# The last unit's results: rows scattered to token order tile by tile, instead of gathered by slot

## What was changed

For the last unit alone, the gather is replaced. A list in memory, `id_rows`, tells for each slot whose row stands there: it is filled with an out-of-range number by one plain store, then GpSimd scatters the places of the tokens into it by slot (`scatter_ids`, 8 indirect transfers of 128 four-byte numbers, a wait after four), behind the row scatter of the last unit; SyncE loads the list into `whose`. As each of the last unit's tiles is evicted, GpSimd scatters its rows by that list to `y_to`, which is in token order (`rows_home`, one indirect transfer a tile, slots of nobody left out); no store to `y_rows` is made. When all have landed, one plain load of 512 KB brings `y_to` into `back`, and the last combines wait for that load alone. The gather of the next-to-last unit no longer waits after four transfers, nor for its end.

```diff
--- before.py
+++ after.py
@@ -134,7 +134,10 @@
     ROOMS = 2
     room_tiles = [max(tiles[u] for u in range(U) if u % ROOMS == r) for r in range(ROOMS)]
     x_rows = [nc.dram_tensor(f"x_rows{r}", (room_tiles[r] * P, 2 * D), F16, kind="Internal").ap() for r in range(ROOMS)]
-    y_rows = [nc.dram_tensor(f"y_rows{u}", (tiles[u] * P, D), F32, kind="Internal").ap() for u in range(U)]
+
+    id_rows = nc.dram_tensor("id_rows", (tiles[U - 1] * P, 1), I32, kind="Internal").ap()
+    y_to = nc.dram_tensor("y_to", (2 * SEQ, D), F32, kind="Internal").ap()
+    y_rows = [nc.dram_tensor(f"y_rows{u}", (tiles[u] * P, D), F32, kind="Internal").ap() for u in range(U - 1)]
 
     with ExitStack() as ctx:
         def sb(name, shape, dt=F32):
@@ -235,6 +238,11 @@
         a_xT = w1_room[:, 2 * GROUP:4 * GROUP].rearrange("p (b n) -> p b n", b=2)
         q32 = w1_room[:, 4 * GROUP:6 * GROUP].rearrange("p (b n) -> p b n", b=2)
         q_sq = w1_room[:, 6 * GROUP:8 * GROUP].rearrange("p (b n) -> p b n", b=2)
+        mine_f = sb("mine_f", [P, 2, TB])
+        mine = sb("mine", [P, 2, TB], I32)
+        nobody_f = sb("nobody_f", [P, MAXT])
+        nobody = sb("nobody", [P, MAXT], I32)
+        whose = sb("whose", [P, MAXT], I32)
         back = sb("back", [P, BATCH, 2, TB, D])
 
 
@@ -289,7 +297,13 @@
         e_y = sem("e_y")
         y_st = [sem(f"y_st{u}") for u in range(U)]
         c_got = [sem(f"c_got{b}") for b in range(BATCH)]
-        c_last = [sem(f"c_last{t}") for t in range(TB)]
+        id_const = sem("id_const")
+        id_ok = sem("id_ok")
+        id_blank = sem("id_blank")
+        id_out = sem("id_out")
+        id_in = sem("id_in")
+        y_out = sem("y_out")
+        y_back = sem("y_back")
         c_part = sem("c_part")
         c_done = sem("c_done")
 
@@ -394,6 +408,18 @@
                 sp.wait_ge(e_y, first[u] + m)
                 sp.dma_start(y_rows[u][k * P:m * P, :].rearrange("(j p) d -> p j d", p=P), y_sb[u % 2][:, k:m, :]).then_inc(y_st[u], 16)
 
+            def load_ids():
+                sp.wait_ge(id_out, 16 * 2 * TB)
+                sp.dma_start(whose[:, 0:tiles[U - 1]], id_rows.rearrange("(j p) o -> p (j o)", p=P),
+                             allow_slow_non_contiguous=True).then_inc(id_in, 16)
+
+            def load_last():
+                sp.wait_ge(y_out, 16 * tiles[U - 1])
+                sp.wait_ge(c_done, BATCH)
+                b = UNITS[U - 1][1][0]
+                sp.dma_start(back[:, b, :, :, :].rearrange("p c t d -> p (c t d)"),
+                             y_to.rearrange("(p k) d -> p (k d)", p=P)).then_inc(y_back, 16)
+
             def store_last(b, t):
                 sp.wait_ge(c_done, order(1, b) + 1 + t)
                 sp.dma_start(out_v[b][:, t, :], res[:, b * TB + t, :]).then_inc(out_st, 16)
@@ -403,6 +429,9 @@
                 sp.dma_start(out_v[b], res[:, b * TB:(b + 1) * TB, :]).then_inc(out_st, 16)
 
             for n in range(TICKS):
+                if n == begin[1] - 11:
+                    sp.wait_ge(id_ok, 2)
+                    sp.dma_start(id_rows.rearrange("(p j) o -> p (j o)", p=P), nobody[:, 0:tiles[U - 1]]).then_inc(id_blank, 16)
                 for u in due(n, begin, -9):
                     load_sorted(u)
                     if u == 0:
@@ -412,8 +441,13 @@
                         sp.dma_start(wqkv[0:1, :], row(b_qkv)).then_inc(bq_in, 16)
                 if n in down_at:
                     u, j = down_at[n]
-                    if j % 2 or j == tiles[u] - 1:
+                    if u == U - 1:
+                        if j == tiles[u] - 1:
+                            load_last()
+                    elif j % 2 or j == tiles[u] - 1:
                         store_rows(u, j - j % 2, j + 1)
+                if n == begin[U - 1] + 4:
+                    load_ids()
                 for b in due(n, final, 5):
                     if b < BATCH - 1:
                         store_out(b)
@@ -451,6 +485,9 @@
             pool.wait_ge(consts, 14)
             g.tensor_copy(centre[:, :], ident[:, :]).then_inc(consts, 1)
             g.memset(b2_s[:, :], 0.0).then_inc(consts, 1)
+            g.iota(mine_f[:, :, :], [[1, 2 * TB]], base=0, channel_multiplier=2 * TB,
+                   allow_small_or_imprecise_dtypes=True).then_inc(id_const, 1)
+            g.memset(nobody_f[:, :], float(1 << 20)).then_inc(id_const, 1)
             g.memset(pick2[:, :], 0.0).then_inc(consts, 1)
             pool.wait_ge(consts, 17)
             g.memset(centre[0:1, :], -1.0).then_inc(consts, 1)
@@ -463,6 +500,22 @@
 
             for m in range(MAXM):
                 g.memset(digit[0:1, m:m + 1], float(E ** m)).then_inc(digits, 1)
+
+            def scatter_ids():
+                b = UNITS[U - 1][1][0]
+                pool.wait_ge(id_blank, 16)
+                for n, (t, c) in enumerate(itertools.product(range(TB), range(2))):
+                    if n and n % PACK == 0:
+                        pool.wait_ge(id_out, 16 * n)
+                    g.indirect_dma_start(id_rows, bass.IndirectOffsetOnAxis(ap=slot_i[:, 1, c, b * TB + t:b * TB + t + 1], axis=0),
+                                         mine[:, c, t:t + 1], None, bounds_check=tiles[U - 1] * P - 1, oob_is_err=False).then_inc(id_out, 16)
+
+            def rows_home(j):
+                if j == 0:
+                    pool.wait_ge(id_in, 16)
+                pool.wait_ge(e_y, first[U - 1] + j + 1)
+                g.indirect_dma_start(y_to, bass.IndirectOffsetOnAxis(ap=whose[:, j:j + 1], axis=0), y_sb[(U - 1) % 2][:, j, :], None,
+                                     bounds_check=2 * SEQ - 1, oob_is_err=False).then_inc(y_out, 16)
 
             def scatter(u):
                 l, bs = UNITS[u]
@@ -488,20 +541,24 @@
                     if l:
                         pool.wait_ge(c_done, order(0, b) + 1)
                     for n, (t, c) in enumerate(itertools.product(range(TB), range(2))):
-                        if u < U - 1 and n and n % PACK == 0:
+                        if u < U - 2 and n and n % PACK == 0:
                             pool.wait_ge(c_got[b], 16 * (2 * TB * l + n))
                         g.indirect_dma_start(back[:, b, c, t, :], None, y_rows[u],
                                              bass.IndirectOffsetOnAxis(ap=slot_i[:, l, c, b * TB + t:b * TB + t + 1], axis=0)
-                                             ).then_inc(c_last[t] if u == U - 1 else c_got[b], 16)
-                    if u < U - 1:
+                                             ).then_inc(c_got[b], 16)
+                    if u < U - 2:
                         pool.wait_ge(c_got[b], 16 * 2 * TB * (l + 1))
 
             for n in range(TICKS):
                 for u in pick_due(n, "scatter"):
                     scatter(u)
-                for u in range(U):
+                    if u == U - 1:
+                        scatter_ids()
+                for u in range(U - 1):
                     if n == fetch[u]:
                         gather(u)
+                if n - 2 in down_at and down_at[n - 2][0] == U - 1:
+                    rows_home(down_at[n - 2][1])
 
         @block.scalar
         def _(act):
@@ -831,7 +888,8 @@
 
                 i = order(1, b)
                 k = b * TB + t
-                dve.wait_ge(c_last[t], 32)
+                if t == 0:
+                    dve.wait_ge(y_back, 16)
                 v.scalar_tensor_tensor(out=part[:, i % 2, t, :], in0=back[:, b, 0, t, :], scalar=wgt[:, 1, 0, k:k + 1],
                                        in1=res[:, k, :], op0=ALU.mult, op1=ALU.add).then_inc(c_part, 1)
                 dve.wait_ge(c_part, i + 1 + t)
@@ -920,6 +978,10 @@
                     weights(1)
                 for g, c in due(n, up_lo_at, 0):
                     weight_up_lo(g, c)
+                if n == 35:
+                    dve.wait_ge(id_const, 2)
+                    v.tensor_scalar(mine[:, :, :], mine_f[:, :, :], 1.0, None, ALU.mult).then_inc(id_ok, 1)
+                    v.tensor_scalar(nobody[:, :], nobody_f[:, :], 1.0, None, ALU.mult).then_inc(id_ok, 1)
                 if n == 33:
                     fold_qkv()
                 for l, starts in ((0, att), (1, {b: t for b, t in final.items() if b < BATCH - 1})):
```

## What the kernel has to compute

```python
logits = layernorm(x) @ W_router + b_router          # top 2 of 8 experts per token
for e in range(8):
    h = relu(x_norm @ W1[e] + b1[e])                 # 128 -> 512
    y = h @ W2[e] + b2[e]                            # 512 -> 128
    final_output += y * softmax_weight[:, e] * chosen[:, e]
x = x + 0.5 * ffn(layernorm(x)); x = x + attn(layernorm(x)); x = x + 0.5 * ffn(layernorm(x))
```

## The kernel as it stood

| | us |
|---|---|
| median of 3 runs | 304.46 |
| profiled execution, its own time | 303.06 |
| span of that execution | 301.3 |
| TensorE busy | 255.8 (85%) |
| VectorE busy | 124.6 (41%) |
| ScalarE busy | 129.5 (43%) |
| GpSimd busy | 131.9 (44%) |

### Profiler output for the unedited kernel

How to read it: one execution, slowest core, us unless ns; L and a number is a source line. 1 busy time by engine, 2 the same in 40 slices (tenths; PEclk the granted TensorE clock), 3 DMA queues, 4 the chain that set the end, 5 groups by cost and what they waited for, 6 DMA issues and landing times. The chain is left out here.

```text
span 301.3 us, 8111 instructions
## 1 busy us (share of the span) xinstructions
PE 255.8 (85%) x2824; PEld 243.5 (81%) x2824; DVE 124.6 (41%) x584; ACT 129.5 (43%) x280; POOL 131.9 (44%) x160
## 2 busy tenths in 40 slices
PE   0774599999999999999969999699999999999100
PEld 0423499999999999989968999689999999999000
DVE  2386935335262228441851347332525323114330
ACT  3454433735355637463535538254363533333000
POOL 8146156435555440255614655005545564555450
PEclk9995789999999999999986999899999999999755
DMA  6997612842392238122254312812194229733330
GB/s 206 335 306 257 131 56 81 151 120 73 89 187 81 54 93 146 38 72 56 80 112 99 78 55 62 167 30 73 54 157 123 73 72 143 167 90 100 93 78 9
DMA packets 64304, 33.49 MB, mean 111 GB/s; under 512 B 35944, under 2 KB 60297, under 8 KB 64267
## 3 DMA queue, kind: packets, MB, share of 16 engines
q1 hardware_dynamic: 59114, 22.48, 33.0%
q0 software_dynamic: 4096, 8.40, 10.3%
q10 hardware_dynamic: 1056, 2.10, 2.1%
HBM read 10.00 MB, written 15.07 MB: 83 GB/s over the span
## 5 line engine op out<-in xcount | busy, mean ns | idle before, releaser
L1055 PE MATMUL bank<-w_s,h_s 128*128 128x128 f32 (+1 forms) x960 | 134.0, 283 | 0.0
L570 ACT ACTIVATE h_s<-bank 128x512 f32<-128x512 f32 x120 | 71.4, 595 | 110.0 <-PE bank L1037 109.6
L1055 PEld LDWEIGHTS bank<-w_s,h_s 128*128 128x128 f32 x960 | 118.3, 194 | 0.4
L479 POOL DMA_INDIRECT x_rows<-x_s,slot_i x64 | 63.6, 993 | 80.3 <-issue 34.2
L493 POOL DMA_INDIRECT back<-y_rows,slot_i x64 | 61.0, 954 | 78.5 <-DMA y_rows<-y_sb 36.4
L1035 PE MATMUL bank<-xT,w_s 128*128 128x128 f16 x480 | 89.5, 223 | 5.5 <-DMA xT<-x_rows 5.5
L1036 PE MATMUL bank<-xT,w_s 128*128 128x128 f16 x480 | 89.5, 223 | 0.0
L1037 PE MATMUL bank<-xT,w_s 128*128 128x128 f16 x480 | 89.5, 223 | 0.0
L806 DVE COPY y_sb<-bank 128x128 f32<-128x128 f32 x120 | 34.8, 290 | 121.4 <-PE bank L1057 121.1
L1035 PEld LDWEIGHTS bank<-xT,w_s 128*128 128x128 f16 (+1 forms) x480 | 48.4, 101 | 8.1 <-DMA xT<-x_rows 5.2
L1036 PEld LDWEIGHTS bank<-xT,w_s 128*128 128x128 f16 (+1 forms) x480 | 48.0, 100 | 1.5 <-issue 1.3
(11 more groups left out here) (108 smaller groups left out, 206.8 us busy)
## 6 DMA issues: line engine op xcount, KB each, us to landing
y_rows<-y_sb SPq DMA_DIRECT2D x56, 128.0 KB
w_raw<-in_L_ffn_W ACTq DMA_DIRECT2D x2, 1024.0 KB, 8.1
w_s<-in_L_ffn_W SPq DMA_DIRECT2D x8, 256.0 KB, 5.4
x_rows<-nought SPq DMA_DIRECT2D x2, 960.0 KB, 9.1
res<-in_L_attn_x SPq DMA_DIRECT2D x4, 256.0 KB, 4.3
x_rows<-x_s,slot_i POOLq DMA_INDIRECT x64, 2.5
back<-y_rows,slot_i POOLq DMA_INDIRECT x64, 2.6
out<-res SPq DMA_DIRECT2D x3, 256.0 KB, 2.7
```

Of the source, the lines that this page charges most:

```text
L479: g.indirect_dma_start(x_rows[u % ROOMS], bass.IndirectOffsetOnAxis(ap=slot_i[:, l, c, t:t + 1], axis=0), x_s[:, t, :, :].rearrange("p h d ...
L570: s.activation(h_s[:, q % 3, :], up_ps[q % 3][:, :], ACT.Relu).then_inc(e_hi, 1)
L1055: mm(o[:, 0:D], h_s[:, q % 3, c * P:(c + 1) * P], w2_s[c][:, bass.ds(e, D)], start=(c == 0), stop=False, skip_group_check=True)
```

## Forecast, written ahead of the run

GpSimd's in-order indirect transfers were taken as the bound: scatters end at 307, then landing 1.6, load 4, combines 3 and tail 7.1 us give a span near 322.5 instead of 301.3; some 21 us on 304.46 make 325 us, 314 to 331.

## On the chip

The edit cost 6.8% of the run time.

The changed kernel takes 324.28 us, the kernel before, on the same chip, 303.48 us: 1.0682 times as long, 95% interval 1.0651 to 1.0712, or 20.7 us more. One execution of the kernel before took 393.38 us and does not count in the ratio; its others took 301.78 to 304.46 us. The profiled execution's own time is 322.09 us, its span 320.4 us (before: 303.06 and 301.3). It is the fastest of the changed kernel's executions, so the traces differ by 19.1 us, 1.6 less than the times.

A forecast was written before the change was run, and what follows sets the result against it.

The forecast's parts named there:

- GpSimd's order bounds the stretch: End of the kernel: GpSimd's in-order list of indirect transfers sets the time, not TensorE; last gather issued 290.93 to 291.87.
- The ids are out near 263.7, the next gather is done at 278, the one behind it at 288, the 15 scatters at 307: GpSimd's queue: next gather starts near 263.7 instead of 247.89; gathers take 10 us of issue each, 15 scatters 19 us.
- The evictions are held until 278 and end near 286, still before GpSimd gets to them: VectorE's combine, before at 272.70, waits for the first gather until 278, delaying the last evictions to about 286.
- Landing 1.6 us, load about 4 us, combines 3 us: Behind the last row scatter: landing 1.6 us as before, 512 KB load about 4, eight combines 3 instead of 0.74.
- From the last combine to the end 7.1 us, unchanged: End of the program: the stretch from 294.18 to the span's end stays 7.1 us behind the last combine.
- The other side: GpSimd keeps pace with the tiles, 300 us: Row scatters: ids and gathers through early, last scatter done at 281, span 297; no own chance, faster by over 2% 0.06.

## Looking back

### Why the prediction was right, and which of its steps missed

The main cause, stated outright: all indirect transfers of the kernel go through GpSimd one after the other, and the change puts eight more, of four bytes a row, right ahead of the two gathers and 15 scatters that the end depends on. They held GpSimd for 18.9 us. The 15 scatters take 9.3 us longer than the eight gathers did, and shorter waits in the two gathers ahead of them give 9.3 us back. So GpSimd's last transfer ended 18.5 us later (310.36 instead of 291.87), and the kernel takes 20.7 us more (324.28 us). With the making of the list left out and everything else of the change kept, the kernel takes 304.59 us, only 2.6 us (0.86%) more than before; with the list's scatters alone added to the kernel before, it takes 12.5 us more.

Point by point:

- *GpSimd's order bounds the stretch.* Right. Moving the combine that held VectorE and TensorE behind the evictions brought the last eviction from 288.0 to 278.9 us and the time moved by less than the intervals can tell (1.0617 against 1.0682 times the time before).
- *The ids are out near 263.7, the next gather is done at 278, the one behind it at 288, the 15 scatters at 307.* Right in kind, 3 us short in all: 266.4, 279.5, 291.1, 310.4. The term that was mis-sized most is the first, the wait for the first four ids: it was put at the 5.81 us that the gathers had there, and was 8.98 us. With that wait left out the kernel takes 315.43 us, 1.0414 times the time before. The Trainium skill says in Perfetto Trace Analysis, section "DMA Instruction — SWDGE (GPSIMD)", that the profile ends such an instruction when the writing of its descriptors, the DMA's work orders, is done, and not when the data have been moved. The trace agrees that the end is not the landing, with 0.97 us for the fourth id scatter and 9.19 us from its start to the landing.
- *The evictions are held until 278 and end near 286, still before GpSimd gets to them.* Right: held until 281.1, the last at 288.0, the first row scatter at 291.4.
- *Landing 1.6 us, load about 4 us, combines 3 us.* Measured 1.2, 4.1 and 2.7. The load's 4 us were partly luck: they were taken from a load of half the size, 256 KB in 4.3 us.
- *From the last combine to the end 7.1 us, unchanged.* This step failed. It was 2.05 us. The 7.1 us before were no tail of the data: the end of the span was the end of GpSimd's drain, 9.2 us behind its last gather, while the output had landed 5 us earlier. After the change the drain ends 8.5 us behind the last scatter, at 318.8, and the longer data path (load and combines) ends at 320.1. So most of what the load and the combines cost is hidden beside the drain: with the load taken out of the chain the kernel still takes 319.43 us, and in that run's trace SyncE has nothing left to do at 308.9 us and waits 7.2 us, until the drain has ended.
- The two misses, 3.4 us too early on GpSimd and 5.1 us too much behind the last combine, nearly cancel: the sum said a span of 322.5 us, and it was 320.4. That the forecast of 325 us is within 0.3% of 324.28 is therefore partly luck.
- *The other side: GpSimd keeps pace with the tiles, 300 us.* It did not happen. Even with a list that cost nothing, the row scatters began at 272.3 us, when 10 of the 15 tiles had been evicted, since both remaining gathers stand ahead of them; the kernel took 304.59 us.

### What to carry to other kernels

Where one engine issues all indirect transfers, count a change in its issues and in its waits: here an issue took 1.25 to 1.28 us whatever it moved, 512 bytes for an id scatter or 64 KB for a gather, and one wait for landing, beside a burst of other loads and stores, 9 us. A transfer that nobody waits for soon still delays everything issued behind it: the list's scatters alone, with nothing reading the list, cost 12.5 us. What follows from it, untested here, is to put such transfers where the issuing engine is idle, not ahead of the critical ones. And look at the end of the program engine by engine: the last data to land need not be what ends the kernel.

### What the runs showed of the hardware

GpSimd's drain at the end of the program ended 8.5 to 9.3 us behind its last indirect transfer in all seven traces of this case: 9.2 us in the kernel before, 8.5 in the changed one, and 9.1, 9.3, 8.5, 8.5 and 8.5 in the five experiments, whether eight gathers or 15 scatters stood ahead of it, and with all data landed 7 us before in one of them. What it does in that time no run here shows. The other engines' drains in the same place lasted 13 ns on SyncE, 0.39 us on VectorE, 0.63 us on ScalarE and 1.0 to 2.3 us on TensorE. The Trainium skill tells in VectorE: DVE Perf Modes, section "The DRAIN you can't avoid", of boilerplate drains of about 12 ns on all five engines, which the runtime puts in before and behind a kernel. Only SyncE's 13 ns here are of that size; these drains bear a line of the kernel itself and need not be the same ones.

The id scatters, of 512 bytes each, kept GpSimd waiting longer beside the transposing loads than gathers of 64 KB did in the same place: 8.3 to 9.3 us in the four kernels that have the ids with their pause, 4.6 and 5.8 us for the gathers of the kernel without the list's making and of the kernel before. The loads are not all of it. With the load and the combines taken out of the chain, the last four id scatters started from 259.58 to 263.41 us, and from 259 to 269 us no packet went through the queue of the loads and stores (q1); yet they landed 2.8, 3.1, 3.6 and 5.6 us after their starts, where the first four, beside the loads, had taken 3.3, 6.0, 7.2 and 8.5 us. No run tells why.
